# Half of each group's token rows turned on TensorE instead of by the transposing DMA, and five result buffers, in a kernel of a Mamba block gated by a mixture of experts

## The chip, the cores and the metric

The kernel runs on the 8 cores of one Trainium2 chip. Each core works on one of the 8 sequences of the batch (1024 tokens of 128 features) with a full copy of all weights, and no core waits for another. The metric is the device time of the slowest core in microseconds (us).

## The reference, cut to what matters

```python
x  = L0_attn_u                                  # (8, 1024, 128) float32
xn = layernorm(x)
s  = mamba2(xn; forward) and mamba2(xn[:, ::-1]; backward), averaged   # conv of 4 taps, selective scan, gate, norm
logits = xn @ router_w.T + expert_bias          # 160 experts
top_w, top_idx = top_k(sigmoid(logits), 8);  top_w = 2.5 * top_w / sum(top_w)
h  = silu(einsum('th,eih->eti', xn, w_gate))    # 64 inner features for each expert
moe = einsum('eti,ehi->th', h * combine, w_down) + silu(xn @ w_gate_shared.T) @ w_down_shared.T
out = x + s * silu(moe)
```

Every token goes to 8 of 160 experts. Only these are computed: the kernel sorts copies of the token rows by pair of experts, multiplies each block of rows by its pair's weights and adds the weighted results up per token.

## The kernel before, in words

The program is a row of stages with a barrier of all engines between them: routing, preparation, a first state-space stage (`run_ssm`, on the first quarter of the sequence), the experts (`run_experts`), the rest of the state-space work (`run_ssm` again) and the end (`write_out`).

**Before the experts.** GpSimd (POOL) writes the copies of the token rows to their places in the DRAM table `token_slots` with 64 indirect DMAs (L94). A row of that table has 256 float16 numbers, 512 bytes: the high and the low part of the 128 features. The rows of one pair of experts start at a multiple of 128, so that a block of 128 rows has one pair's weights. Four blocks, 512 rows, are a group (`GROUP` is 4, `GS` 512). How many groups have rows depends on the data of a core; each core reads the number (`total`) and leaves the loop two groups after the last one.

**The experts, the stage of the change.** Step g does this on each engine, in this order:

- SyncE (SP): a transposing DMA of group g+5 from `token_slots` into `x_t` (L1181), features on the partitions and tokens along the row; there are six such buffers (`NX`), and the wait is for the up-products that read the buffer last (`up_ready`).
- TensorE (PE): the up-products of group g, three float16 products for each of four blocks (L1236 to L1238); then the down-products of group g-2 (L1245, `LAG` is 2); every fifth step two products of the coming stage's convolution (L692).
- ScalarE (ACT): SiLU of group g out of PSUM (L1267), then the copy of the down result of group g-2 from PSUM into one of the `y` buffers (L1274). There are three (`NY`), so the copy waits until the store three groups back has landed (`stored`). L704 and L725 are parts of the convolution.
- VectorE (DVE): the mask of group g-1, four instructions that set rows outside a pair's half to zero (L1294); in three of five steps two taps of the convolution (L717).
- POOL: the store of the result of group g-2 into the same DRAM table (L1203).

Each engine takes its own instructions in order, so what stands behind a waiting one waits too. All buffers of the stage are pieces of one large tile, `gate_stage`, whose name the trace shows for `x_t`, `raw`, `hidden` and `y` alike.

**After the experts.** POOL fetches the result rows back by token with 64 indirect DMAs (L101), its memset of `rest` (L87) between two of them, while the state-space work runs. Then `write_out` weighs and adds the last rows (L1376) and writes the output.

## Time and profile before

| | before |
|---|---|
| runs, us | 341.14, 357.79, 348.19; median 348.19 |
| profiled execution, us | 342.55 |
| its span on the slowest core (core 3), us | 340.8 |
| spans of the other cores, us | 331.8 to 339.9 |
| busy share of the span | PE 54%, PEld 44%, DVE 66%, ACT 43%, POOL 61% |
| DMA | 53891 packets, 47.72 MB, mean 140 GB/s |
| the expert stage on core 3, us from the span's start | 150.4 to 232.1 |

The times of the profile are us from a core's first instruction. PE is the matmuls of TensorE, PEld its weight loads. A row's "idle before" says how long the engine had nothing to do and what ended that. The profiled execution's 342.55 us are the 340.8 us of the slowest core and 1.7 us around them.

### The profile page before, as it was taken

The numbers are of one execution on the slowest core, as the hardware profiler recorded it, in microseconds if no ns is written. First come the engines' busy times: TensorE is split into PE (matmuls) and PEld (weight loads), VectorE is DVE, ScalarE is ACT, GpSimd is POOL, SyncE is SP. The second block draws the span as 40 slices with busy tenths as digits, with TensorE's granted clock in tenths as the row PEclk, the third lists the DMA queues.
The fourth block names the chain that finished last, engine by engine and source line by source line (L and its number), as shares of the span: only waits on it lengthen the run. The fifth ranks groups of instructions, "written<-read, shape, count | busy, mean of one in ns | idle before, by whom it ended". The sixth has DMA issues, their size and how long they took to land. (4 is left out here: it accounts for less than half of the span.)

```text
span 340.8 us, 4960 instructions; the slowest of 8 cores (331.8 to 340.8 us)
## 1 busy us (share of the span) xinstructions
PE 185.6 (54%) x1261; PEld 150.7 (44%) x1261; DVE 226.2 (66%) x732; ACT 147.2 (43%) x367; POOL 208.3 (61%) x301
## 2 busy tenths in 40 slices
PE   0545241064769620008978889818898887881000
PEld 0425000052457510007867777606687686771000
DVE  1689778017878999603765674505999999665842
ACT  0530025646755610004656466424669877542300
POOL 3600378878988888840323243316878888887884
PEclk9997555555569975556999999985979997898555
DMA  6999459617931111129999999980111111113321
GB/s 203 285 361 321 169 166 320 267 38 249 338 131 38 40 38 40 38 62 182 202 174 268 219 236 209 205 170 27 45 40 39 47 40 38 47 41 87 87 59 31
DMA packets 53891, 47.72 MB, mean 140 GB/s; under 512 B 40580, under 2 KB 44036, under 8 KB 52836
## 3 DMA queue, kind: packets, MB, share of 16 engines
q1 hardware_dynamic: 45460, 30.51, 38.1%
q0 software_dynamic: 6256, 15.48, 14.7%
q10 hardware_dynamic: 2144, 1.37, 1.7%
q8 instruction: 13, 0.21, 0.3%
q14 instruction: 18, 0.15, 0.2%
HBM read 17.12 MB, written 21.32 MB: 113 GB/s over the span
## 5 line engine op out<-in xcount | busy, mean ns | idle before, releaser
L94 POOL DMA_INDIRECT token_slots<-x_parts,slot x64 | 70.1, 1096 | 42.6 <-issue 23.8
L101 POOL DMA_INDIRECT gate_stage<-token_slots,slot x64 | 62.0, 969 | 20.2 <-SPq L755 5.1
L1203 POOL DMA_DIRECT2D token_slots<-gate_stage x27 | 20.4, 755 | 57.3 <-ACT gate_stage L1274 57.3
L1294 DVE SCALAR_TENSOR_TENSOR gate_stage<-place,bound,gate_stage 128x128 f32<-128x128 f32 x112 | 31.6, 347 | 35.2 <-ACT gate_stage L1267 34.8
L1236 PE MATMUL ex_up_ps<-gate_stage,wg 128*128 128x128 f16 x116 | 23.9, 228 | 36.9 <-DMA gate_stage<-token_slots 32.5
L1267 ACT ACTIVATE gate_stage<-ex_up_ps,gate_back 128x512 f32<-128x512 f32 x29 | 20.0, 689 | 36.8 <-PE ex_up_ps L1238 36.8
L1245 PE MATMUL ex_y_ps<-wd,gate_stage 128*128 x216 | 31.0, 286 | 3.4 <-ACT gate_stage L1274 3.3
L1236 PEld LDWEIGHTS ex_up_ps<-gate_stage,wg 128*128 x116 | 11.5, 99 | 40.4 <-issue 39.3
L1245 PEld LDWEIGHTS ex_y_ps<-wd,gate_stage 128*128 128x128 f32 x216 | 26.1, 191 | 6.2 <-issue 4.3
L87 POOL MEMSET rest<- 128x256 f32 x88 | 28.6, 326 | 0.1
L1274 ACT ACTIVATE gate_stage<-ex_y_ps 128x512 f32<-128x512 f32 x27 | 16.2, 599 | 27.8 <-DMA token_slots<-gate_stage 26.7
L1036 DVE TENSOR_TENSOR_SCAN s_reach<-s_decay_ps,ident 128x512 f32<-128x512 f32 x16 | 19.5, 1216 | 12.4 <-PE s_decay_ps L849 11.8
L692 PE MATMUL s_u_ps<-xt,w_in 128*128 128x259 f32 x48 | 18.9, 532 | 11.5 <-DVE s_conv_sums L717 4.7
L1238 PE MATMUL ex_up_ps<-gate_stage,wg 128*128 128x128 f16 x116 | 24.0, 227 | 0.0
L1237 PE MATMUL ex_up_ps<-gate_stage,wg 128*128 128x128 f16 x116 | 23.6, 224 | 0.0
L739 DVE SCALAR_TENSOR_TENSOR zero<-code,picked 128x160 f32<-128x160 f32 x64 | 20.0, 381 | 0.0
L1376 DVE SCALAR_TENSOR_TENSOR moe<-gate_stage,pick_w,moe 128x128 f32<-128x128 f32 x32 | 11.2, 351 | 12.9 <-DMA gate_stage<-token_slots,slot 8.0
L717 DVE SCALAR_TENSOR_TENSOR picked<-s_u_ps,conv_w,picked 128x256 f32<-128x256 f32 x48 | 19.5, 474 | 0.0
L692 PEld LDWEIGHTS s_u_ps<-xt,w_in 128*128 128x128 f32 x48 | 10.6, 248 | 16.6 <-DVE s_conv_sums L717 6.2
L717 DVE SCALAR_TENSOR_TENSOR s_conv_sums<-s_u_ps,conv_w,s_conv_sums 128x256 f32<-128x256 f32 x24 | 10.1, 478 | 8.8 <-ACT s_conv_sums L704 8.6
L116 POOL TENSOR_TENSOR moe<-moe,gate_stage 128x128 f32<-128x128 f32 x32 | 15.1, 470 | 0.8 <-issue 0.3
L884 PEld LDWEIGHTS s_y_ps<-x_parts,s_score 128*128 128x128 f32 x96 | 13.5, 203 | 0.7
(234 smaller groups left out, 522.7 us busy)
## 6 DMA issues: line engine op xcount, KB each, us to landing
token_slots<-zero SPq DMA_DIRECT2D x18, 512.0 KB, 12.4
token_slots<-gate_stage POOLq DMA_DIRECT2D x27, 256.0 KB, 6.1
gate_stage<-in_w_gate_dram SPq DMA_DIRECT2D x4, 1280.0 KB, 13.2
wd<-in_w_down_dram SPq DMA_DIRECT2D x4, 1280.0 KB
token_slots<-x_parts,slot POOLq DMA_INDIRECT x64
gate_stage<-token_slots,slot POOLq DMA_INDIRECT x64
gate_stage<-token_slots SPq DMA_TRANSPOSE x34, 6.2
wg<-in_x_dram SPq DMA_DIRECT2D x2, 256.0 KB, 5.3
```

Source lines behind the costliest of these rows:

```text
L87: nc.gpsimd.memset(m.rest[:], 0.0).then_inc(m.rested, 1)
L94: nc.gpsimd.indirect_dma_start(out=m.dram.slots, out_offset=bass.IndirectOffsetOnAxis(ap=m.slot[:, k:k + 1], axis=0), in_=m.x_parts[:, k / ...
L101: nc.gpsimd.indirect_dma_start(out=m.fetched[:, k, :], out_offset=None, in_=m.dram.slot_out, in_offset=bass.IndirectOffsetOnAxis(ap=m.slot ...
L692: nc.tensor.matmul(self.u_ps[T % 2][:], m.w_in[:, d, cols], m.xt[:, at:at + SS + NCONV - 1], start=True, stop=True).then_inc(self.S["u_rea ...
L717: nc.vector.scalar_tensor_tensor(acc, self.u_ps[T % 2][:, at:at + SS], m.conv_w[:, d, g, tap:tap + 1], acc, ALU.mult, ALU.add).then_inc(se ...
L739: nc.vector.scalar_tensor_tensor(m.zero[:, NE * (k % hits):NE * (k % hits + 1)], m.code[:, k // TOP, :], m.code8[:, k:k + 1], m.picked[:, ...
L1203: pool.dma_start(rows(m.dram.slot_out, k), y[k % NY][:]).then_inc(stored[k % NY], 16)
L1236: nc.tensor.matmul(out, weights(m.wg_hi, at), xh, start=True, stop=False)
L1237: nc.tensor.matmul(out, weights(m.wg_hi, at), xl, start=False, stop=False)
L1238: last = nc.tensor.matmul(out, weights(m.wg_lo, at), xh, start=False, stop=True)
L1245: last = nc.tensor.matmul(y_ps[g % 2][:, P * c:P * (c + 1)], hidden[g % NHIDDEN][:, c, :], weights(m.wd, at), start=True, stop=True)
L1294: last = nc.vector.scalar_tensor_tensor(hidden[g % NHIDDEN][:, c, :], m.place[:], m.bound[:, n:n + 1], raw[g % NHIDDEN][:, c, :], ALU.is_l ...
```

## The change

In a group, the first two of the four blocks of rows (`TURNED` is 2) are still loaded by the transposing DMA, which now moves 256 rows. The other two are loaded as they stand by a plain DMA into one of four new buffers `x_in` (`NIN`). TensorE turns them with four 128x128 float16 transposes into PSUM (`xt_ps`, two buffers), and VectorE copies the 128x512 float16 result into the same `x_t` buffer. TensorE turns group g+1 ahead of the up-products of group g, and VectorE copies group g+1 ahead of the mask of group g-1. The up-products of a group now wait for both the transposing DMA and the copy.

The result buffers `y` are five instead of three. SP waits at the stage's end for the plain loads too.

So that there are semaphores enough, the two state-space stages share one set instead of having one each; the second stage's waits count on from the first's, and some that were left out at its start stand there now, all for counts reached in the first stage.

```diff
-LAG, NX = 2, 6
+LAG, NX, NIN = 2, 6, 4
+TURNED = 2
...
-        S = {n: sem(n) for n in names.split()}
+        S = m.ssm_sems
...
-                K, d = UPS * (s[0] - s_from) + j, j % 2
+                K, d = UPS * s[0] + j, j % 2
...
-        NY, NHIDDEN, CONV_STEP = 3, 3, 5
+        NY, NHIDDEN, CONV_STEP = 5, 3, 5
...
         x_t = [carve([2, GS], F16) for _ in range(NX)]
+        x_in = [carve([GROUP - TURNED, 2 * DM], F16) for _ in range(NIN)]
...
+        xt_ps = [ps(f"xt_ps{k}", [P, 2, P * (GROUP - TURNED)], F16) for k in range(2)]
...
-                    sp.dma_start_transpose(out=x_t[g % NX][:], in_=m.dram.slots[GS * g:GS * (g + 1), :]
+                    sp.dma_start_transpose(out=x_t[g % NX][:, :, 0:P * TURNED], in_=m.dram.slots[GS * g:GS * g + P * TURNED, :]
                                            ).then_inc(loaded[g % NX], 16)
 
+            def load_plain(g):
+                if g < NGROUPS:
+
+                    need(sp, S["turned"], g - NIN + 1)
+                    rest_of = m.dram.slots[GS * g + P * TURNED:GS * (g + 1), :].rearrange("(c p) d -> p c d", p=P)
+                    sp.dma_start(x_in[g % NIN][:], rest_of).then_inc(arrived[g % NIN], 16)
+
...
             for g in range(NX - 1):
                 load(g)
-            total = groups(sp, lambda g: load(g + NX - 1), LAG)
+                if g < NIN - 1:
+                    load_plain(g)
+
+            def step(g):
+                load_plain(g + NIN - 1)
+                load(g + NX - 1)
+
+            total = groups(sp, step, LAG)
...
+            def turn(g):
+                if g < NGROUPS:
+
+                    pe.wait_ge(arrived[g % NIN], 16 * (g // NIN + 1))
+                    need(pe, S["xt_copied"], g - 1)
+                    for c in range(GROUP - TURNED):
+                        for s in range(2):
+                            last = nc.tensor.transpose(xt_ps[g % 2][:, s, P * c:P * (c + 1)],
+                                                       x_in[g % NIN][:, c, DM * s:DM * (s + 1)], m.ident16[:])
+                    last.then_inc(S["turned"], 1)
+
...
                 pe.wait_ge(loaded[g % NX], 16 * (g // NX + 1))
+                pe.wait_ge(S["xt_copied"], g + 1)
                 need(pe, S["silu_done"], g - 1)
...
             def step(g):
+                turn(g + 1)
                 up(g)
...
             pe.wait_ge(m.down_loaded, 16 * NCH)
+            turn(0)
             total = groups(pe, step, LAG)
...
+            def copy_turned(g):
+                if g < NGROUPS:
+                    dve.wait_ge(S["turned"], g + 1)
+                    need(dve, S["up_ready"], g - NX + 1)
+                    nc.vector.tensor_copy(x_t[g % NX][:, :, P * TURNED:], xt_ps[g % 2][:]).then_inc(S["xt_copied"], 1)
+
             def step(g):
+                copy_turned(g + 1)
                 mask(g - 1)
...
+            copy_turned(0)
             total = groups(dve, step, LAG)
```

**The start of the expert stage on TensorE.** `ex_x_loaded0` counts the transposing loads of a buffer, `ex_x_arrived` the plain ones, `ex_xt_copied` VectorE's copies. Before:

```order
116 L1139 TENSOR_LOAD total [waits down_loaded]
117 L1139 ISA x2
118 L1227 TENSOR_LOAD pair_row
119 L1236 ISA [waits ex_x_loaded0]
120 L1236 MATMUL ex_up_ps<-gate_stage,wg 128x128
```

With the change, in the same place:

```order
116 L1242 MATMUL ex_xt_ps<-ident,gate_stage 128x128 [waits ex_x_arrived0,down_loaded]
117 L1242 MATMUL ex_xt_ps<-ident,gate_stage 128x128 x3
118 L1140 TENSOR_LOAD total
119 L1140 ISA x2
120 L1242 MATMUL ex_xt_ps<-ident,gate_stage 128x128 [waits ex_x_arrived1]
121 L1242 MATMUL ex_xt_ps<-ident,gate_stage 128x128 x3
122 L1255 TENSOR_LOAD pair_row
123 L1265 ISA [waits ex_xt_copied,ex_x_loaded0]
124 L1265 MATMUL ex_up_ps<-gate_stage,wg 128x128
```

The transposes of groups 0 and 1 now stand ahead of the first up-product, which so comes behind the plain load of group 1.

**The same place on SyncE**, which issues the loads. Before:

```order
15 L1181 DMA_TRANSPOSE gate_stage<-token_slots 128x2x512 [waits scattered,more_zeroed]
16 L1181 DMA_TRANSPOSE gate_stage<-token_slots 128x2x512 x4
17 L1139 TENSOR_LOAD total
18 L1139 ISA x2
19 L1181 DMA_TRANSPOSE gate_stage<-token_slots 128x2x512
20 L1181 DMA_TRANSPOSE gate_stage<-token_slots 128x2x512 [waits ex_up_ready] x17
```

With the change:

```order
15 L1182 DMA_TRANSPOSE gate_stage<-token_slots 128x2x256 [waits scattered,more_zeroed]
16 L1190 DMA gate_stage<-token_slots 128x2x256
17 L1182 DMA_TRANSPOSE gate_stage<-token_slots 128x2x256
18 L1190 DMA gate_stage<-token_slots 128x2x256
19 L1182 DMA_TRANSPOSE gate_stage<-token_slots 128x2x256
20 L1190 DMA gate_stage<-token_slots 128x2x256
21 L1182 DMA_TRANSPOSE gate_stage<-token_slots 128x2x256 x2
22 L1140 TENSOR_LOAD total
23 L1140 ISA x2
24 L1190 DMA gate_stage<-token_slots 128x2x256
25 L1182 DMA_TRANSPOSE gate_stage<-token_slots 128x2x256
26 L1190 DMA gate_stage<-token_slots 128x2x256 [waits ex_turned]
```

Each step has two loads of 256 rows where it had one of 512. In a step the plain load of group g+3 stands ahead of the transposing load of group g+5, and behind that of group g+4, which waited for the up-products of group g-2.

**The copies of results on ScalarE**, from the fifth group on. `ex_y_stored` counts the landed stores of a result buffer. Before:

```order
108 L1267 ACTIVATE gate_stage<-ex_up_ps,gate_back 128x512 [waits ex_masked,ex_up_ready]
109 L1274 ACTIVATE gate_stage<-ex_y_ps 128x512 [waits ex_y_stored2,ex_y_ready]
110 L1267 ACTIVATE gate_stage<-ex_up_ps,gate_back 128x512 [waits ex_masked,ex_up_ready]
111 L1274 ACTIVATE gate_stage<-ex_y_ps 128x512 [waits ex_y_stored0,ex_y_ready]
112 L1267 ACTIVATE gate_stage<-ex_up_ps,gate_back 128x512 [waits ex_masked,ex_up_ready]
```

With the change:

```order
108 L1298 ACTIVATE gate_stage<-ex_up_ps,gate_back 128x512 [waits ex_masked,ex_up_ready]
109 L1305 ACTIVATE gate_stage<-ex_y_ps 128x512 [waits ex_y_stored0,ex_y_ready]
110 L1298 ACTIVATE gate_stage<-ex_up_ps,gate_back 128x512 [waits ex_masked,ex_up_ready]
111 L1305 ACTIVATE gate_stage<-ex_y_ps 128x512 [waits ex_y_stored1,ex_y_ready]
112 L1298 ACTIVATE gate_stage<-ex_up_ps,gate_back 128x512 [waits ex_masked,ex_up_ready]
```

The order on ScalarE is the same; what a copy waits for is the store of five groups back, not of three.

## Rows read from the trace of the kernel before

**Rows 1.** Span and granted TensorE clock of each core.
```profile
core 0: 339.9 us, clock 0.759
core 3: 340.8 us, clock 0.773
```

**Rows 2.** The fetches after the stage: cores 0 and 3; ns min/median/max, first to last start.
```profile
L101 POOL DMA_INDIRECT gate_stage<-token_slots,slot x64: 949/957/1172, 232.0 to 334.0; - x64
...
L101 POOL DMA_INDIRECT gate_stage<-token_slots,slot x64: 949/957/1172, 232.1 to 335.0; - x64
```

**Rows 3.** First up-product of each block, cores 0 and 3; four blocks are a group.
```profile
L1236 PE MATMUL ex_up_ps<-gate_stage,wg x124: 218/224/314, 152.1 to 223.4; 128*128 128x128 f16 x124
...
L1236 PE MATMUL ex_up_ps<-gate_stage,wg x116: 219/219/314, 154.6 to 221.1; 128*128 128x128 f16 x116
```

**Rows 4.** Who waited for whom on core 3, 160 to 222 us: total, times, longest.
```profile
ACT gate_stage L1274 <- DMA token_slots<-gate_stage: 21.7, 13, 3.7
```

**Rows 5.** Timeline of stores and result copies, core 3: start, us, idle before.
```profile
172.83 0.75 POOL L1203 DMA_DIRECT2D token_slots<-gate_stage  x1 [1.84 <-ACT gate_stage L1274]
...
182.08 0.60 ACT L1274 ACTIVATE gate_stage<-ex_y_ps 128x512 f32<-128x512 f32 x1 [2.79 <-DMA token_slots<-gate_stage]
```

**Rows 6.** DMA queues and issues of core 3, 160 to 220 us: packets, MB, share; last column us to landing.
```profile
q1 hardware_dynamic: 28624, 7.11, 86.5%
q0 software_dynamic: 1840, 6.03, 33.3%
...
gate_stage<-token_slots SPq DMA_TRANSPOSE x28, 6.6
```

**Rows 7.** The same for 151 to 159 us, when only the transposing loads run.
```profile
q1 hardware_dynamic: 5276, 1.31, 92.3%
```

**Rows 8.** The same for 310.5 to 316 us, a plain load of 1024 rows of 512 bytes.
```profile
q1 hardware_dynamic: 1040, 0.52, 32.9%
```

**Rows 9.** The same for 170 to 180 us, the transposing loads.
```profile
gate_stage<-token_slots SPq DMA_TRANSPOSE x5, 8.1
```

**Rows 10.** Timeline of TensorE, two steps without a wait.
```profile
178.65 1.04 PE L692 MATMUL ex_u_ps<-xt,w_in 128*128 128x259 f32 x4
179.53 0.22 PE L1236 MATMUL ex_up_ps<-gate_stage,wg 128*128 128x128 f16 x1
...
180.19 1.11 PE L1245 MATMUL ex_y_ps<-wd,gate_stage 128*128 x8
181.14 0.22 PE L1236 MATMUL ex_up_ps<-gate_stage,wg 128*128 128x128 f16 x1
```

**Rows 11.** Timeline of VectorE, back to back.
```profile
199.48 0.87 DVE L717 SCALAR_TENSOR_TENSOR ex_conv_sums<-ex_u_ps,conv_w,ex_conv_sums 128x256 f32<-128x256 f32 x2
200.27 1.13 DVE L1294 SCALAR_TENSOR_TENSOR gate_stage<-place,bound,gate_stage 128x128 f32<-128x128 f32 x4
201.31 0.87 DVE L717 SCALAR_TENSOR_TENSOR ex_conv_sums<-ex_u_ps,conv_w,ex_conv_sums 128x256 f32<-128x256 f32 x2
```

**Rows 12.** VectorE out of PSUM elsewhere, by form: count, busy us, mean ns.
```profile
L1046 DVE TENSOR_TENSOR s_score<-s_reach,s_gx_ps 128x512 f32<-128x512 f32 x16 | 10.8, 676 | 0.0
...
L418 DVE COPY bound<-rt_table_ps 128x256 f32<-128x256 f32 x1 | 0.4, 425 | 1.0 <-PE rt_table_ps L284 1.0
```

**Rows 13.** The stage's start: timelines of SyncE's queue and of TensorE.
```profile
150.45 6.63 SPq L1181 DMA_TRANSPOSE gate_stage<-token_slots  x5
...
154.62 0.28 PE L1236 MATMUL ex_up_ps<-gate_stage,wg 128*128 128x128 f16 x1 [32.55 <-DMA gate_stage<-token_slots]
```

**Rows 14.** The plain loads of x at the kernel's start.
```profile
DMA to landing us min/median/max: 3.7/5.3/7.0
```

**Rows 15.** All stores of the stage: cores 0 and 3.
```profile
L1203 POOL DMA_DIRECT2D token_slots<-gate_stage x29: 750/750/822, 159.0 to 226.4; - x29
...
L1203 POOL DMA_DIRECT2D token_slots<-gate_stage x27: 750/750/822, 161.9 to 226.3; - x27
```

**Rows 16.** Busy time, core 3: PE, PEld, DVE, ACT, POOL, granted clock, DMA share, GB/s.
```profile
160.00:220.00 60.00, 52.47 (x517) 45.25 (x516) 39.16 (x131) 35.49 (x67) 18.86 (x25) 1.00 1.21 221
```

33 lines of the change are left out of this document (18 added, 15 removed).

## The prediction, made before the changed kernel was run

> **What bounds the kernel now.** Read first the spans and clocks by core [rows 1]: core 0 and core 3 are the two longest, and they differ in their work. Then the rows of the fetches [rows 2]. From the first fetch to the end core 0 takes 339.9 - 232.0 = 107.9 us and core 3 takes 340.8 - 232.1 = 108.7. Nothing in that part is touched but the numbers that waits count to, all reached long before, so I cost the shared semaphores at nothing, and what the expert stage gains or loses arrives at the end in full. The stage is the only place to price.
>
> Its pace comes from the first product of each block [rows 3]. Core 0 has 124 of them, 31 groups; they run from 152.1 to 223.4 us, of which the last group's own blocks take some 0.6, so a group takes (71.3 - 0.6) / 30 = 2.36 us. Core 3: 29 groups, (66.5 - 0.8) / 28 = 2.35.
>
> Who sets that pace is in the waits [rows 4]: the copy of a result out of PSUM waited 21.7 us of 62 for the store of three groups back to land. One case in the timeline [rows 5]: the store issued at 172.83 lets the copy start at 182.08, 9.25 us for three groups. ScalarE's SiLU stands behind the waiting copy, the mask behind that, the down-product behind the mask. TensorE looks busy (52.5 of 60 us, [rows 16]), but it has slack, below.
>
> Behind that stands the DMA. From 160 to 220 us its load is above one [rows 16], queue 1 (loads) alone 86.5%, queue 0 (stores) 33.3% [rows 6]. Alone, the transposing loads use 92.3% of 8 us for 5276 packets [rows 7]: 22.4 ns of an engine for 256 bytes, and with the 1056 packets of a load, 1.48 us a group on 16 engines. A store is 33.3% of 60 us over 25, 0.80. Together 2.28, just under the pace of 2.36. So removing the buffers' wait alone would give at most 0.08 us a group by this count: both halves of the change are needed.
>
> **The prices after the change, for one group.**
>
> *DMA.* Half the transposing packets: 0.74 us. The plain half is 256 packets of 512 bytes and their 16 small ones. Such a load later in the kernel used 32.9% of 5.5 us for 1040 packets [rows 8], 27.8 ns each, so 272 x 27.8 / 16 = 0.47. With the store 0.80: 2.01 us instead of 2.28. If a plain row cost what a transposing one does, the sum would stay 2.28; that is the upper end. The Trainium skill ("Advanced Engine Details and Errata", X-Bar Transpose) says that transposing DMAs are as fast as regular ones; by it this half of the change removes nothing. The rows disagree so far: 512 bytes are 44.8 ns transposed against 27.8 plain, though from different stretches.
>
> *TensorE.* A step with nothing to wait for takes 181.14 - 179.53 = 1.61 us [rows 10]; the convolution before it took 179.53 - 178.65 = 0.88 and comes every fifth step, 0.18. The change adds four float16 transposes. I price them as the products of the same shape in that step, which start 0.055 us apart (12 of them fill the 180.19 - 179.53 = 0.66 us up to the down-products [rows 10]), 0.22; the upper end is one record's 0.22 us without overlap for each, 0.88. The work has the shape of the former, so 0.22: the floor is 2.01 (2.67 at the upper end, which has its share in rival 3).
>
> *VectorE.* Back to back, a mask takes 201.31 - 200.27 = 1.04 and a pair of taps 200.27 - 199.48 = 0.79 [rows 11], the latter in three of five steps: 1.51. The new copy reads 512 float16 numbers of PSUM per partition. An instruction over as many elements out of PSUM took 676 ns, a plain copy with as many bytes (256 float32) 425 [rows 12]. Less the 0.08 by which a record overlaps the next one (0.87 against 0.79), that is 0.60 or 0.35. I take the first, since it has as many elements: the floor is 2.11. It is the highest of the three.
>
> *ScalarE.* SiLU and copy are 0.68 and 0.60 as before, and with five buffers a landing of 9.25 us is spread over five groups, 1.85. This wait is under the other floors; where a landing is later than 5 x 2.15 = 10.7 it would come back.
>
> *SyncE.* Five transposing issues took 6.63 us [rows 13], 1.33 each. Half of that and about 0.5 for a plain one are less than 1.33 in a step of 2.1 us, so it costs nothing; if an issue cost 1.33 whatever its size, it would be 1.8, still covered.
>
> I take 2.15 us a group: VectorE's floor and a little for waits. For core 0: 30 x (2.36 - 2.15) = **-6.3 us**. For core 3: 28 x 0.20 = -5.6.
>
> *The start.* The first up-product came 4.2 us after the first load was issued [rows 13]. It now stands behind the transposes of group 1, whose plain load is SyncE's fourth: issued after two half transposing and one plain, 1.33 + 0.5 = 1.8 us, landing 3.7 us later at the least [rows 14] (5.5 at the 5.3 of the middle row, later still), then four transposes at the low clock and a semaphore, 0.5: 6.0 us instead of 4.2. **+1.9 us** with the issue's own start; ends +1 and +3.5.
>
> *The end.* On core 0 the last store is issued 226.4 - 223.4 = 3.0 us after the last block [rows 3, 15] and the first fetch follows 5.6 later [rows 2]. Products, down-products, copy and semaphores make about 2.5 without a wait for a buffer, and a store lands a little sooner with fewer packets beside it, 0.3: **-0.8 us**. On core 3 the last copies did wait: 5.2 becomes 2.5, and 5.8 becomes 5.3, -3.2.
>
> Sum for core 0: 339.9 - 6.3 + 1.9 - 0.8 = 334.7. Core 3: 340.8 - 5.6 + 1.9 - 3.2 = 333.9. Core 0 ends last. With the 1.7 us that the profiled execution has around its span: 336.4 against 342.55, 1.8% less. The median of the runs shown, 348.19, is 5.6 us above that execution and the fastest run, 341.14, just under it; my sum stands to the execution and the fastest run.
>
> **Rivals.**
>
> 1. *The copy is packed, and everything drops to the next floor.* Were it 0.35, VectorE's floor would be 1.86 and TensorE and DMA would set 2.01, say 2.03: 30 x 0.33 = -9.9, and 339.9 - 9.9 + 1.9 - 0.8 + 1.7 = 332.8. The Trainium skill ("VectorE: DVE Perf Modes", What auto-detection actually checks) says that two elements go through per cycle if every tensor is 16-bit with step 1, which these are; by it this is the case. No row here shows a 16-bit read of PSUM. Against it: three engines at the same floor seldom run without waiting for each other. Chance 0.25.
>
> 2. *Plain rows are no cheaper.* DMA stays at 2.28 a group. Then 2.28 to 2.35: -2.4 to -0.3, and 340.3 to 342.4. For it: the load is above one [rows 16], all cores do this at once, and two kinds of transfer now share one queue. Chance 0.20.
>
> 3. *TensorE waits for the plain load* (slower than before). The transposes of group g+1 stand ahead of the up-products of group g in TensorE's one queue, so a late plain load stops everything, though its rows are not needed until a step later. The load of group G is issued after the up-products of G-5 and after one transposing issue (0.7); it is needed before those of G-1, three steps and a down-product (1.0) on. With p for a step and L from issue to landing: 3p + 1.0 = 0.7 + L + 0.2, p = (L - 0.1) / 3. It decides from L = 6.6, and makes a step longer than before from L = 7.2. Transposing loads landed after 6.6 us in the median from 160 to 220 [rows 6], and after 8.1 in the worst stretch [rows 9]. At 8.1 p is 2.67: 30 x 0.31 = +9.3, and 339.9 + 9.3 + 1.9 - 0.8 + 1.7 = 352.0. Against it: each load is half as large, nothing was in a hurry before (five groups ahead), and a load with an empty DMA took 3.7 [rows 14]. Transposes that do not overlap, 2.67 a group, would end in the same place. Chance of either 0.08.
>
> 4. *The granted clock falls.* It was 1.00, 2.4 GHz, from 160 to 220 [rows 16]. At 1.2 GHz TensorE's floor doubles to 4.0, and the kernel would take 30 x 1.7 = 51 us more. Since TensorE idles less than before, I give it 0.02.
>
> **How the numbers follow.** The forecast has 0.45. Its own range goes with a group of 2.10 to 2.22 us, 334.9 to 338.5, and with the start's ends 334 to 340. The line of 2% is at 335.7 (342.55 x 0.98), and about 2% is what a measurement of this kernel can tell from no change. Of the forecast's 0.45 I put 0.19 under that line. Faster by over 2%: 0.19 + 0.25 = 0.44. Within: 0.26 + 0.20 = 0.46. Slower: 0.08 + 0.02 = 0.10. Low end: rival 1 with the floors at 2.00 and a start of +1: 331, and 330.5 for the end. High end: rival 2 at 342.4, and some us for the scatter that puts the median of the runs above the profiled execution: 345.
>
> **What would show it.** In the changed profile the copy out of `ex_xt_ps` is near 0.68 us (0.43 for rival 1), VectorE is the fullest engine from 160 to 215 us, and it waits little. ScalarE's result copies wait almost nothing for stores. The first products of blocks are 2.1 to 2.2 us a group apart, the first one 6 us after the first load's issue. Plain packets of 512 bytes take about 28 ns; 40 or more speaks for rival 2. TensorE waiting for a DMA ahead of its transposes after the first group is rival 3. The forecast is wrong if the load of the DMA engines stays what sets the pace, or if the part behind the first fetch is no longer 108 us long.

## The result, and the profile after

The changed kernel takes 347.63 us in the median (345.29 to 362.40, 21 runs) where the kernel before, on the same chip, takes 343.39 (340.55 to 357.79, 21 runs). The ratio is 1.0149, 95% interval 1.0121 to 1.0177: 1.5% slower, where 1.8% faster was forecast. The time lies outside the range of 330.5 to 345.

The ratios rest on undisturbed runs; in the profiled executions of the changed kernel and of e2, e5, e8, e9, e10, e12 and e16 some cores of one die were disturbed (here behind the stage: that part takes 118.0 and 121.8 us on cores 4 and 5, 107 to 108 on the six others), so their totals, 355.9 us here, are not compared. Spans and clocks by core, to be held against [rows 1]:

```profile
core 0: 343.9 us, clock 0.780
core 1: 336.2 us, clock 0.775
core 2: 336.9 us, clock 0.777
core 3: 340.3 us, clock 0.770
...
core 5: 354.2 us, clock 0.773
```

The first up-product of each block, the stores and the fetches of core 0 (count, ns min/median/max, first and last start), the rows that answer to [rows 3, 15, 2]:

```profile
L1265 PE MATMUL ex_up_ps<-gate_stage,wg x124: 219/219/314, 157.1 to 228.9; 128*128 128x128 f16 x124
...
L1220 POOL DMA_DIRECT2D token_slots<-gate_stage x29: 750/750/822, 166.2 to 231.3; - x29
...
L102 POOL DMA_INDIRECT gate_stage<-token_slots,slot x64: 949/958/1078, 236.6 to 338.0; - x64
```

31 groups: (71.8 - 0.8) / 30 = 2.37 us a group, against 2.36 before. Read on core 0 alone, the pace is as it was. Over all cores it is not: before, the paces of cores 0 to 7 were 2.35, 2.20, 2.45, 2.35, 2.34, 2.25, 2.22, 2.22 us; after, all lie between 2.35 and 2.40. The cores that ran at 2.2 lost most. The whole stage, from the first load to the first fetch, is 3.1 us longer in the mean of the cores (83.0 against 79.9); the ratio stands for 5 us, and two profiled executions do not locate the rest. From the last store to the first fetch it is 236.6 - 231.3 = 5.3 us, and 107.3 us from there to the end.

Who waits for whom on core 0 from 160 to 222 us (total, times, longest), against [rows 4]:

```profile
DVE gate_stage L1333 <- PE ex_xt_ps L1242: 16.7, 17, 3.6
ACT gate_stage L1298 <- PE ex_up_ps L1267: 15.8, 22, 2.8
ACT gate_stage L1305 <- PE ex_y_ps L1274: 8.6, 21, 0.5
PEld ex_up_ps L1265 <- issue: 3.6, 9, 0.9
```

The 21.7 us that ScalarE's copy waited for stores are gone. The other engines now wait for TensorE. The busy times of that stretch (PE, PEld, DVE, ACT, POOL; granted clock, DMA share, GB/s) against [rows 16], and the DMA queues and issues against [rows 6]:

```profile
160.00:220.00 60.00, 57.72 (x622) 51.15 (x621) 47.17 (x154) 36.88 (x66) 18.11 (x24) 0.98 1.03 219
```

```profile
q1 hardware_dynamic: 21986, 7.08, 65.1%
q0 software_dynamic: 1791, 5.90, 37.0%
...
token_slots<-gate_stage POOLq DMA_DIRECT2D x24, 256.0 KB, 4.2
gate_stage<-token_slots SPq DMA_DIRECT2D x27, 128.0 KB, 3.7
gate_stage<-token_slots SPq DMA_TRANSPOSE x28, 4.4
```

The relief of the DMA is real and larger than forecast: 27 groups' loads used 86.5% of 60 us before, 1.92 us a group; now 27.5 use 65.1%, 1.42, and the DMA's share of the stretch falls from 1.21 to 1.03. A transposing load lands after 4.4 us instead of 6.6. It did not shorten the kernel, since TensorE has records in 57.7 of 60 us.

What TensorE does is in two stretches of its timeline (start, length). First a step in which it waits for nothing, from one first up-product to the next:

```profile
184.37 0.39 PE L1242 MATMUL ex_xt_ps<-ident,gate_stage 128*128 128x128 f16 x4
184.59 0.22 PE L1265 MATMUL ex_up_ps<-gate_stage,wg 128*128 128x128 f16 x1
...
186.21 0.39 PE L1242 MATMUL ex_xt_ps<-ident,gate_stage 128*128 128x128 f16 x4
186.43 0.22 PE L1265 MATMUL ex_up_ps<-gate_stage,wg 128*128 128x128 f16 x1
```

A step is 186.43 - 184.59 = 1.84 us against 1.61 [rows 10], and the four transposes take 184.59 - 184.37 = 0.22 of it: that term of the forecast was exact. But of the 30 steps on core 0, counted from 0, only three are as short (11, 12 and 16). Here is a usual one and, from the view of line 1255 in those microseconds (count, ns min/median/max, first and last start), what stands in TensorE's queue before the last row:

```profile
216.38 0.22 PE L1265 MATMUL ex_up_ps<-gate_stage,wg 128*128 128x128 f16 x1
...
218.18 0.39 PE L1242 MATMUL ex_xt_ps<-ident,gate_stage 128*128 128x128 f16 x4
218.71 0.23 PE L1265 MATMUL ex_up_ps<-gate_stage,wg 128*128 128x128 f16 x1
```

```profile
L1255 PEldq TENSOR_LOAD <-pair_row x1: 607/607/607, 217.8 to 217.8; - x1
```

This step is 2.33 us. Every second group TensorE's sequencer reads eight pair numbers from SBUF into registers (line 1227 before, 1255 after). That takes 0.6 us, and the next up-product starts 0.9 us after the read does. Nothing runs beside it but what was queued. The short step above has such a read in it as well, at 185.0 us:

```profile
L1255 PEldq TENSOR_LOAD <-pair_row x1: 587/587/587, 185.0 to 185.0; - x1
```

There it costs nothing. That step stands right behind two products of the convolution, which take 0.88 us, so that the sequencer can run ahead and products are still queued while it reads; this reason is inferred from where the short steps stand, and no run tests it by itself. Behind a read that does hold TensorE up the up-products then start less densely: the first ones of a group's four blocks spread over 214.82 - 214.05 = 0.77 us in such a step, 0.50 in an undisturbed one. So on core 0 every step from 18 on takes 2.25 to 2.40 us, with a read in it or without. The kernel before has the same reads; on its slower cores they lay in part beside waits.

The start on core 0, SyncE's queue and TensorE's first work, against [rows 13]:

```profile
150.13 1.33 SPq L1182 DMA_TRANSPOSE gate_stage<-token_slots  x1
151.51 0.55 SPq L1190 DMA_DIRECT2D gate_stage<-token_slots  x1
152.12 1.20 SPq L1182 DMA_TRANSPOSE gate_stage<-token_slots  x1
153.37 0.58 SPq L1190 DMA_DIRECT2D gate_stage<-token_slots  x1
...
156.23 0.61 PE L1242 MATMUL ex_xt_ps<-ident,gate_stage 128*128 128x128 f16 x4 [1.70 <-DMA gate_stage<-token_slots]
157.14 0.28 PE L1265 MATMUL ex_up_ps<-gate_stage,wg 128*128 128x128 f16 x1 [0.30 <-issue]
```

The issue of half as many rows still holds SyncE for 1.2 us, so the plain load of group 1 is issued 3.2 us after the first load, and the first up-product comes 157.1 - 150.1 = 7.0 us after it.

### The profile page after: what moved, and what is told of

It reads as the page before. It is cut to its first block and busy times, and to the rows that moved or that the text cites. A ratio compares the mean times of both kernels' runs of the same rounds, so it can differ in the third digit from the quotient of the medians.

```text
span 354.2 us, 5414 instructions; the slowest of 8 cores (336.2 to 354.2 us)
## 1 busy us (share of the span) xinstructions
PE 193.9 (55%) x1405; PEld 158.2 (45%) x1405; DVE 238.0 (67%) x767; ACT 150.7 (43%) x369; POOL 208.4 (59%) x302
## 5 line engine op out<-in xcount | busy, mean ns | idle before, releaser
L1333 DVE COPY gate_stage<-ex_xt_ps 128x512 f16<-128x512 f16 x31 | 13.1, 421 | 34.4 <-PE ex_xt_ps L1242 34.4
L1325 DVE SCALAR_TENSOR_TENSOR gate_stage<-place,bound,gate_stage 128x128 f32<-128x128 f32 x116 | 32.7, 343 | 0.0
L1274 PE MATMUL ex_y_ps<-wd,gate_stage 128*128 x224 | 32.0, 286 | 0.0
L1242 PE MATMUL ex_xt_ps<-ident,gate_stage 128*128 128x128 f16 x124 | 12.7, 228 | 34.9 <-DMA gate_stage<-token_slots 34.9
L1274 PEld LDWEIGHTS ex_y_ps<-wd,gate_stage 128*128 128x128 f32 x224 | 27.1, 191 | 2.3 <-issue 0.2
L1242 PEld LDWEIGHTS ex_xt_ps<-ident,gate_stage 128*128 128x128 f16 x124 | 9.7, 102 | 36.8 <-issue 33.5
L1265 PE MATMUL ex_up_ps<-gate_stage,wg 128*128 128x128 f16 x120 | 24.7, 227 | 2.5 <-issue 1.1
L1267 PE MATMUL ex_up_ps<-gate_stage,wg 128*128 128x128 f16 x120 | 24.7, 227 | 0.0
L1266 PE MATMUL ex_up_ps<-gate_stage,wg 128*128 128x128 f16 x120 | 24.3, 224 | 0.0
L117 POOL TENSOR_TENSOR moe<-moe,gate_stage 128x128 f32<-128x128 f32 x32 | 15.0, 468 | 15.3 <-ACT gate_stage L124 14.8
L1305 ACT ACTIVATE gate_stage<-ex_y_ps 128x512 f32<-128x512 f32 x28 | 16.7, 598 | 10.4 <-PE ex_y_ps L1274 10.4
```

Source lines behind the costliest of these rows:

```text
L1242: last = nc.tensor.transpose(xt_ps[g % 2][:, s, P * c:P * (c + 1)], x_in[g % NIN][:, c, DM * s:DM * (s + 1)], m.ident16[:])
L1265: nc.tensor.matmul(out, weights(m.wg_hi, at), xh, start=True, stop=False)
L1266: nc.tensor.matmul(out, weights(m.wg_hi, at), xl, start=False, stop=False)
L1267: last = nc.tensor.matmul(out, weights(m.wg_lo, at), xh, start=False, stop=True)
L1274: last = nc.tensor.matmul(y_ps[g % 2][:, P * c:P * (c + 1)], hidden[g % NHIDDEN][:, c, :], weights(m.wd, at), start=True, stop=True)
L1325: last = nc.vector.scalar_tensor_tensor(hidden[g % NHIDDEN][:, c, :], m.place[:], m.bound[:, n:n + 1], raw[g % NHIDDEN][:, c, :], ALU.is_l ...
```

## The experiments

My theory (A): the changed kernel runs at TensorE's own stream of instructions, 1.84 us of products, 0.18 of convolution (0.12, as it turned out below) and about 0.35 for the reads; the kernel before has the same stream at 2.15 and a loaded DMA just above it. Rivals: VectorE's copy, the wait for plain loads, the number of buffers. Ratios are to the kernel before on the same chip. In the table the pace is worked out as above, "first product" counts from the first transposing load's issue, "gap" is from the last store to the first fetch (medians of the eight cores), and the stage is from the first transposing load to the first fetch (mean of the cores), all in us of one profiled execution.

| kernel | ratio, 95% interval | first product | pace | gap | stage |
|---|---|---|---|---|---|
| before | 1 | 4.4 | 2.30 | 5.3 | 79.9 |
| changed | 1.0149 (1.0121 to 1.0177) | 6.9 | 2.37 | 5.1 | 83.0 |
| e1_ny5 | 0.9976 (0.9920 to 1.0032) | 4.0 | 2.16 | 8.8 | 78.2 |
| e2_turned_ny3 | 1.0115 (1.0073 to 1.0157) | 7.0 | 2.38 | 5.1 | 83.3 |
| e3_before_once | 0.9938 (0.9873 to 1.0003) | 4.4 | 2.17 | 10.2 | 79.1 |
| e4_turned_once | 0.9992 (0.9945 to 1.0040) | 7.9 | 2.19 | 6.3 | 80.2 |
| e5_ny5_four | 1.0001 (0.9955 to 1.0048) | 4.0 | 2.26 | 8.1 | 81.4 |
| e6_turned_four | 1.0140 (1.0075 to 1.0206) | 7.7 | 2.41 | 5.1 | 84.5 |
| e7_half_loaded | 0.9678 (0.9642 to 0.9714) | 2.8 | 2.14 | 5.2 | 72.6 |
| e8_plain_first | 1.0132 (1.0043 to 1.0222) | 3.6 | 2.51 | 5.1 | 83.2 |
| e9_short_copy | 1.0138 (1.0076 to 1.0201) | 7.2 | 2.43 | 5.2 | 85.0 |
| e10_turned_one | 1.0132 (1.0073 to 1.0191) | 7.1 | 2.40 | 5.4 | 84.8 |
| e11_turned_split | 1.1056 (1.0993 to 1.1119) | 8.0 | 3.38 | 4.6 | 113.7 |
| e12_split_act | 1.0966 (1.0887 to 1.1045) | 5.2 | 3.39 | 4.6 | 111.4 |
| e14_act_start | 1.0049 (0.9996 to 1.0103) | 4.7 | 2.45 | 5.2 | 83.3 |
| e15_ny5_only_needed | 0.9889 (0.9847 to 0.9932) | 4.0 | 2.15 | 4.8 | 75.1 |
| e16_only_needed | 0.9990 (0.9942 to 1.0037) | 4.2 | 2.26 | 4.7 | 76.9 |
| e17_turned_only_needed | 1.0037 (0.9995 to 1.0079) | 7.2 | 2.32 | 4.7 | 81.6 |
| e18_act_only_needed | 1.0013 (0.9961 to 1.0064) | 4.5 | 2.35 | 4.7 | 80.0 |

### The buffers alone, and the change without them (e1, e2)

```diff
-        NY, NHIDDEN, CONV_STEP = 3, 3, 5
+        NY, NHIDDEN, CONV_STEP = 5, 3, 5
```

> The kernel before with five result buffers and nothing else. Theory A (TensorE's instruction stream sets the least step: 2.20 us a group before, 2.35 with the turning; stores only add to that on some cores): no copy waits for a store, all cores step at about 2.20 us, the slow cores lose 4 to 5 us and 1 to 3 more at the end, so the kernel takes about 336 us, 1.5 to 2% less than before. Theory B (the DMA sets the pace, 2.28 us a group): the step stays at 2.28 or above and the time within 1% of before. Theory C (waits for result buffers are the only bound): well under 2.2 us a group.

> The changed kernel with three result buffers again. Theory A: TensorE's stream at 2.35 us a group already hides most of the store's landing, which is shorter with the lighter DMA; the time is that of the changed kernel or up to 1% more. Rival (the five buffers carry a gain that the turning hides): 2% or more above the changed kernel.

With five buffers alone TensorE reaches its own pace on seven of eight cores. Core 1 (first up-products, stores, fetches), and the DMA queue 1 and the transposing loads from 219 to 230 us:

```profile
L1236 PE MATMUL ex_up_ps<-gate_stage,wg x116: 219/219/314, 155.8 to 216.7; 128*128 128x128 f16 x116
...
L1203 POOL DMA_DIRECT2D token_slots<-gate_stage x27: 750/750/822, 163.4 to 219.1; - x27
...
L101 POOL DMA_INDIRECT gate_stage<-token_slots,slot x64: 949/957/1092, 229.5 to 331.4; - x64
```

```profile
q1 hardware_dynamic: 3123, 0.77, 63.2%
...
gate_stage<-token_slots SPq DMA_TRANSPOSE x2, 9.6
```

(60.9 - 0.8) / 28 = 2.15 us a group, but the first fetch comes 229.5 - 219.1 = 10.4 us after the last store, with transposing packets still moving. What the pace gained, the end gave back. In the changed kernel the two extra buffers give nothing that can be measured: the intervals of its ratio with three and with five overlap.

### The reads of pair numbers (e3, e4, e5, e6, e11)

e3 (on the kernel before with five buffers) and e4 (on the changed one) read the numbers of two groups once and use them for all groups, so that later products take wrong weights; e5 and e6 read sixteen for four groups.

```diff
-                if g % 2 == 0:
+                if g == 0:
...
-                    offsets[g], offsets[g + 1] = at[:GROUP], at[GROUP:]
+                    for n in range(NGROUPS + 1):
+                        offsets[n] = at[GROUP * (n % 2):GROUP * (n % 2 + 1)]
```

> The kernel before with five result buffers, and the pair numbers of the weights are read by TensorE's sequencer once, for the first two groups, and used for all groups, so the weights of the later ones are wrong ones; every product is still made. Theory A: without the read of 0.6 us and its drain in every second step the sequencer's floor falls by about 0.4 us a group to 1.8, and the next bound shows: 1.9 to 2.1 us a group, 3 to 8 us less than with five buffers alone. Theory B: 2.28 us a group, the same as with five buffers alone.

> The changed kernel with the pair numbers read once, as in the run before this one (weights of later groups wrong, all products made). Theory A: the step falls from 2.35 to the sum of TensorE's own work, 2.0 to 2.05 us a group, some 9 to 10 us less than the changed kernel, about 337. Theory B (the loads or the DMA set the step): 2.3 us a group and no change.

> The kernel before with five result buffers, TensorE's sequencer reading its pair numbers once for four groups in place of once for two (same numbers, half as many reads). Theory A (before, the DMA's backlog is the bound, TensorE's instruction stream lies right beneath it): the pace between the first products of groups falls by at most 0.05 us from the 2.15 to 2.17 us of the kernel with five buffers alone, the gap from the last store to the first gather stays at 8 to 11 us, and the time is within 0.7% of the kernel before (ratio 0.993 to 1.000). Rival B (the stream is the bound of the kernel before too): each read saved gives 0.4 to 0.5 us of every four groups, 0.1 us a group, some 3 us in all, ratio 0.990 or less, with the gap at the end unchanged.

> The changed kernel with TensorE's pair numbers read once for four groups in place of once for two. Theory A (TensorE's instruction stream is the bound of the changed kernel at 2.36 us a group): reading once for all took 0.19 us a group and 1.5% away; half of the reads gone gives half of it, pace 2.25 to 2.28 us, and the ratio to the kernel before falls from 1.015 to 1.004 to 1.009 (345 to 347 us). Rival B (a read costs by its length, so one of 16 numbers costs twice one of 8; or the gain of the last run came from something else): pace 2.33 to 2.38 us, ratio 1.012 to 1.018.

In the changed kernel the reads are worth 1.5%: 1.0149 without the edit, 0.9992 with it. Two first up-products of e4, of groups 25 and 26 on core 0:

```profile
213.56 0.22 PE L1266 MATMUL ex_up_ps<-gate_stage,wg 128*128 128x128 f16 x1
...
215.40 0.22 PE L1266 MATMUL ex_up_ps<-gate_stage,wg 128*128 128x128 f16 x1
```

All its steps from 24 on take these 1.84 us, where the changed kernel takes 2.33 to 2.38: there a read costs about 1 us in its two steps. Over the whole stage the pace falls only from 2.37 to 2.19, because TensorE now waits for loads (core 2, 160 to 216 us):

```profile
PEld ex_xt_ps L1242 <- DMA gate_stage<-token_slots: 4.9, 7, 1.6
PE ex_xt_ps L1242 <- DMA gate_stage<-token_slots: 3.5, 5, 1.4
```

The DMA engines need not be the reason. SyncE's queue is nearly full in e4: on core 2 its issues add up to 55 of the 59 us from 157 to 216. One step of it:

```profile
203.04 1.19 SPq L1182 DMA_TRANSPOSE gate_stage<-token_slots  x1
204.37 0.49 SPq L1190 DMA_DIRECT2D gate_stage<-token_slots  x1
204.90 1.27 SPq L1182 DMA_TRANSPOSE gate_stage<-token_slots  x1
```

At 1.86 us for the two issues of a step, and one of about 2 us now and then, the issuing is close to TensorE's 1.84 and may itself be the next limit of the changed kernel. Whether it or the DMA engines delay the loads is not separated.

On the kernel before with five buffers the same edit gives 0.4% (0.9976 to 0.9938, within the intervals), and the gap grows to 10.2 us: the pace stays as it was (2.16 and 2.17) and TensorE waits for loads instead.

e5 missed both its expectations in the pace (2.26 where 2.10 to 2.17 was expected) and e6 came out as its rival B, by which a read costs by its length. The rows of all reads on core 0 in e6 and in e11 (two numbers at a time); those of the changed kernel, eight numbers, take 0.59 us at the least:

```profile
L1255 PEldq TENSOR_LOAD <-pair_row x8: 1107/1146/1859, 156.2 to 223.6; - x8
```

```profile
L1275 PEldq TENSOR_LOAD <-pair_row x64: 532/538/1232, 154.0 to 259.6; - x64
```

Two numbers take 0.53 us at the least, eight 0.59, sixteen 1.11: sixteen cost as much as two reads of eight, so nothing is saved, and two cost nearly as much as eight. So e11, which has four times the reads, should lose much, and does:

```diff
             for c, at in enumerate(offsets.pop(g)):
...
+                    if c % 2 == 0:
+                        read(g + LAG + 1, c // 2)
```

> The changed kernel with the same pair numbers read, but two at a time behind the first and third down-product of each group, one group ahead, in place of eight at once ahead of every second group's up-products. A read of 8 took 0.60 us and one of 16 took 1.12, so one of 2 should take 0.15 to 0.25, and a down-product takes 0.22 us on TensorE, behind which the sequencer could do it. Theory A (the reads cost the pace 0.19 to 0.35 us a group because TensorE runs empty behind them): pace falls to 2.18 to 2.28 us, ratio to the kernel before 0.999 to 1.007. Rival B (the sequencer has no time left beside the products' instructions): each read costs its whole time wherever it stands, two of 0.2 us a group, pace 2.36 to 2.50, ratio 1.015 to 1.025.

It is 10.6% slower; both expectations were far off. It does give a price of a read without anything removed, if one of two numbers costs what one of eight does: three reads more in two groups cost 2 x (3.38 - 2.37) = 2.02 us, 0.67 each, 0.34 us a group. Theory A adds 1.61 + 0.18 + 0.34 = 2.13 (e1, e7 and e15 show 2.14 to 2.16) and 1.84 + 0.18 + 0.34 = 2.36 (the changed kernel shows 2.37). One term is too high and one too low: the convolution stands in only four steps of the stage (0, 5, 10 and 15), which is 4 x 0.88 / 30 = 0.12 us a group. What is left, 2.14 - 1.61 - 0.12 = 0.41 in e7 and 2.37 - 1.84 - 0.12 = 0.41 in the changed kernel, is the same in both. It is the reads, with the thinner products behind them, and the slow first step (3.5 us on core 0; the granted clock was 0.52 from 157 to 162 us).

### What the DMA holds (e7)

Only the first 256 rows of a group are loaded; blocks 2 and 3 take the columns of blocks 0 and 1, so half of the rows is left out of the result.

```diff
-        sp.dma_start_transpose(out=x_t[g % NX][:], in_=m.dram.slots[GS * g:GS * (g + 1), :]
+        sp.dma_start_transpose(out=x_t[g % NX][:, :, 0:P * 2], in_=m.dram.slots[GS * g:GS * g + P * 2, :]
```

> The kernel before with five result buffers and only the first 256 of each group's 512 token rows loaded, by the transposing DMA; the products of blocks 2 and 3 take the columns of blocks 0 and 1 instead, so that the other half of the rows is left out of the result. No turning, no copy, no plain load: the DMA's relief without anything added on TensorE or VectorE. Theory A (before, the DMA is the bound and TensorE's stream lies right beneath it at 2.15 us): pace 2.13 to 2.18 us on every core, the gap from the last store to the first gather falls to 5 to 6 us from the 8 to 10 of five buffers alone, ratio 0.975 to 0.988. Rival B (the DMA's backlog is the stores', not the loads'): the gap stays at 7 us or more and the ratio is 0.992 to 1.000. Rival C (what slows the changed kernel is the smaller, more frequent transposing issue on SyncE): here the pace would be 2.3 us or more.

The pace is 2.13 to 2.17 on every core and the gap 5.2, as by theory A; the gain, 3.2%, is larger than its range. The profile has 7.3 us less in the stage (72.6 against 79.9), 2.1%, and 1.6 of them are the earlier first product; what the ratio shows beyond that is not located. Core 2's queue of loads from 160 to 216 us:

```profile
q1 hardware_dynamic: 14759, 3.56, 39.8%
```

This is what relief of the DMA is worth when TensorE pays nothing for it; at 0.80 us of loads a group it is over twice the relief of the change, so an upper end. The smaller transposing issue slows nothing here (rival C).

### VectorE's copy, and the size of the turned part (e9, e10)

e9 copies 8 of 256 columns per half (blocks 2 and 3 use the columns of 0 and 1, half of the rows left out); e10 has `TURNED = 3`, one block turned.

> The changed kernel with VectorE's copy cut to 8 of its 256 columns; the products of blocks 2 and 3 take the columns of blocks 0 and 1, so that half of the rows is left out of the result. All transfers, all turnings on TensorE and the hand-overs stay. Theory A (TensorE's own instructions set the pace: turning 0.22 us, reading the pair numbers some 0.35 us a group): pace unchanged at 2.33 to 2.40 us, ratio to the kernel before 1.011 to 1.018. Rival B (the chain turning, copy on VectorE, products is what a step waits for): the copy's 0.35 us comes off part of the steps, pace 2.15 to 2.28, ratio 0.995 to 1.006.

> The changed kernel with one block of four turned on TensorE in place of two (384 rows by the transposing load, 128 plainly). Theory A (TensorE's stream sets the pace, each turned block adds 0.1 us a step, and the DMA is relieved by half as much): undisturbed step 1.73 us, pace 2.24 to 2.30 us, gap from the last store to the first gather 5.2 to 7 us, first product still 6.5 to 7 us after the first load's issue since SyncE's issues stay as many and as long; ratio to the kernel before 1.000 to 1.009. Rival B (the turning costs a fixed amount a step, by its hand-overs): pace 2.33 or more, ratio 1.012 to 1.018.

e9 stays at 1.0138: the length of VectorE's copy is not what a step waits for (the hand-over itself stayed in). Its row in the changed kernel:

```profile
L1333 DVE COPY gate_stage<-ex_xt_ps x32: 411/424/425, 154.6 to 228.0; 128x512 f16<-128x512 f16 x32
```

e10's undisturbed step is 1.73 us, as theory A expected (1.61, 1.73, 1.84 for none, one and two blocks). But its pace, 2.35 to 2.50, and its ratio, 1.0132, are those of rival B, a fixed cost a step. From group 18 on, where the loop's steps stand under conditions and no convolution is left, the median core takes 2.19 us a step in e7 and e15 (no block turned), 2.33 in e10 (one) and 2.34 in the changed kernel (two). So there turning costs some 0.15 us, and one block about as much as two. That the products of theory A add up for two blocks is thus in part luck. I have not separated whether the fixed part is the sequencer's time for the extra waits or something else; it stays open.

### The start (e8, e12, e14)

e8 issues the three plain loads ahead of the five transposing ones on SyncE. e14 issues them on ScalarE's queue, e12 does the same on top of e11.

```diff
+            act.wait_ge(m.more_zeroed, 16 * (ZCHUNKS - ZFIRST))
+            act.wait_ge(m.scattered, 16 * SCATTERS)
+            for g in range(NIN - 1):
...
+                act.dma_start(x_in[g % NIN][:], rest_of).then_inc(arrived[g % NIN], 16)
```

> The changed kernel with one edit in the stage's prologue: SyncE issues the three plain loads first and the five transposing ones after them, in place of alternating. Theory A (each issue of a transposing load holds SyncE 1.2 us whatever its size, a plain one 0.6, and the first product waits for the plain load of group 1 being issued fourth and turned): the first product comes 5.3 to 6.2 us after the first load's issue in place of 7.0, all else the same, so ratio to the kernel before 1.010 to 1.013 against 1.015 of the changed kernel. Rival B (the first product waits for something else, such as the transposing load's landing): 6.8 us or more, and with the first transposing load issued 1.8 us later it might be 7.5 us; ratio 1.015 to 1.019.

> As the kernel with the reads two at a time, and the first three plain loads issued on ScalarE's queue, so that SyncE issues only the five transposing ones ahead of the loop. Theory A (the start is set by SyncE's issues, 1.2 us for each transposing load whatever its size): the first product comes 4.5 to 5.5 us after the first load's issue in place of 7.0 and the second group is not late either, so 1.5 to 2.5 us less than the kernel with the split reads alone, ratio to the kernel before 0.993 to 1.002. Rival B (the landing of the transposing loads behind the earlier stage's transfers sets the start, or what is gained at the start is lost to a wait for the second or third group's load): within 0.2% of the kernel with split reads alone.

> The changed kernel with one edit: the first three plain loads are issued on ScalarE's queue, so that SyncE issues the five transposing ones alone ahead of the loop; reads of the pair numbers as in the changed kernel. Theory A (the start is SyncE's issues, the rest is TensorE's own stream and stays): first product 4.9 to 5.5 us after the first transposing load's issue in place of 7.0, pace 2.35 to 2.40 us, gap at the end 5.2 us, ratio to the kernel before 1.006 to 1.011. Rival B (what is gained at the start is given back at the second and third group, as with the plain loads issued first): ratio 1.013 to 1.017.

In e8 the first product comes 3.6 us after the first transposing load, but that is itself issued behind the plain ones (1.45 us on core 2), and the second and third steps last 3.2 to 4.7 us (cores 2, 3 and 5): the stage is as long as before the edit, and the ratio's interval is too wide to tell its two expectations apart. e12 is far from both of its expectations, since the reads of e11 are in it; against e11 its first product comes 2.8 us sooner, its stage is 2.3 us shorter and its ratio lower by 0.009, with intervals that overlap: by the profile the start's gain is kept at that slow pace. In e14 the first product is 2.2 us sooner, and the profile shows it given back (core 2):

```profile
148.08 6.54 SPq L1182 DMA_TRANSPOSE gate_stage<-token_slots  x5
155.76 0.41 SPq L1190 DMA_DIRECT2D gate_stage<-token_slots  x1
```

The fourth group's plain load is issued 7.7 us after the first load, and TensorE's steps 1 and 2 take 3.41 and 3.42 us. On core 2 the fourth group starts 14.8 us after the first load's issue in e14 and 14.7 in the changed kernel. The stage is 83.3 us against 83.0. The ratio, 1.0049, says 1% better, against the profile; e18 below was made for that.

### Loads that nothing reads (e15 to e18), and a kernel that beats both

SyncE runs five groups ahead and stops when the others do, so it loads five groups that nothing multiplies. In these kernels a load has the condition under which TensorE uses it.

```diff
-                for n in range(max(0, g - 1), min(g + NX, NGROUPS)):
+                for n in range(max(0, g - 1), min(g + 1, NGROUPS)):
...
-            total = groups(sp, lambda g: load(g + NX - 1), LAG)
+            total = groups(sp, lambda g: load(g) if g >= NX - 1 else None, LAG)
```

> The kernel before with five result buffers, and SyncE loading only the groups that TensorE multiplies (a core's count and two more), where before it loads five further ones that nothing reads; the loads' places in the program stay in order, only their conditions change. In the kernel with five buffers alone TensorE's pace was 2.15 us a group, but the first gather came 6.5 to 10.4 us after the last store, in which 3351 transposing packets still moved on core 1. Theory A (what is late at the end is the backlog of transposing loads): the gap falls to 4.5 to 6 us, pace stays 2.14 to 2.20, the stage is 3 to 4 us shorter than with five buffers alone, ratio to the kernel before 0.982 to 0.992. Rival B (the gap is the stores' own landing): gap 7 us or more, ratio 0.993 to 1.001.

> The kernel before with three result buffers and the unread loads left out as above. Theory A: the wait for stores keeps the pace at 2.20 to 2.35 us on most cores, but the last 10 us run with fewer transfers; the gap is 4.5 to 5.5 in place of 5.0 to 6.9, ratio 0.990 to 0.998. Rival B (no backlog where the buffers' wait throttles the stage): ratio 0.998 to 1.002.

> The changed kernel with the unread loads left out, both kinds. Theory A (its DMA has no backlog, its pace is TensorE's own stream at 2.36): pace unchanged, gap 4.5 to 5.2 us in place of 5.1, ratio to the kernel before 1.010 to 1.016. Rival B (the unread loads hold the changed kernel back as well): ratio 1.005 or less.

> As the changed kernel with unread loads left out, and the first three plain loads issued on ScalarE's queue. In the run with that edit alone the first product came 2.2 us sooner (4.7 us after the first load's issue), but the second and third steps took 3.4 us each, since the fourth group's plain load stood behind five transposing issues on SyncE. Theory A (given back at the third group, as the profile showed): time within 0.3% of the kernel with the unread loads left out alone. Rival B (the ratio 1.005 measured there is real): 0.5% or more below it.

e15, core 1 (fetches, transposing loads):

```profile
L101 POOL DMA_INDIRECT gate_stage<-token_slots,slot x64: 949/957/1169, 223.0 to 324.1; - x64
...
L1181 SPq DMA_TRANSPOSE gate_stage<-token_slots x29: 1223/1488/3522, 151.0 to 203.5; - x29
```

e1 issued 34 transposing loads there, the last at 220.0 us; e15 issues 29, the last at 203.5. The gap falls from 8.8 to 4.8 us with the median pace unchanged, so the late end of e1 was the backlog of unread loads and not the stores (rival B falls). Not every core is free of waits for loads: cores 3, 7 and 6 step at 2.21, 2.27 and 2.40 us, and core 6 waits 4.8 us in all for loads. The kernel is 1.1% faster than before (0.9889, 0.9847 to 0.9932): five buffers without unread loads beat both kernels. With three buffers (e16) the same edit gives nothing measurable: there the wait for stores holds TensorE back, and the loads keep up. Alone the two edits measure 0.2% (e1) and 0.1% (e16), neither clear of zero, the pair 1.1%. The pair and e1 ran on different chips and their intervals just touch; that the pair is better than e1 rests on the stage as well, 75.1 us against 78.2.

For the changed kernel (e17) I expected 1.010 to 1.016, and it is 1.0037, in the range of its rival B. Its profile shows less: the stage is 81.6 us against 83.0, 1.4 us or 0.4%, with 0.4 us less at the end, 0.05 us less a group and a first product 0.3 us later. Part of the difference may lie between the chips of the two comparisons; I can't say more. e18 is 0.24% under e17, within its 0.3% (A), and 1.6 us shorter in the stage, so the start is worth between nothing and 0.5%. Even with both edits the changed kernel stays behind e15.

## Why the prediction was wrong, point by point

- **The pace** is the step that failed, by two of its floors. The 2.15 was VectorE's floor of 2.11 and a little for waits. With the copy at 0.42 us a record instead of 0.68 that floor is 1.86, as under rival 1, and sets nothing: VectorE is busy for 47.2 of 60 us, TensorE for 57.7. And TensorE's floor, put at 1.61 + 0.18 + 0.22 = 2.01 from products alone, came out at about 2.36. The step of [rows 10] does have a read in it:

```profile
L1227 PEldq TENSOR_LOAD <-pair_row x1: 756/756/756, 179.8 to 179.8; - x1
```

But the step stands right behind the convolution, where a read costs nothing, and the forecast took it for all steps. Reads and what they drag along are worth 0.34 to 0.41 a group over the stage, 0.5 from group 24 on (e4, e7, e11). The forecast of 2.15 was 0.22 below what came: 30 x 0.22 = 6.6 us on core 0, most of the miss. The same floor for the kernel before, 2.13, would have shown that cores at 2.20 had nothing to gain and 0.16 to lose.
- **Which cores were read.** Cores 0 and 3 ran at 2.36, and the forecast took them for the kernel. Four others ran at 2.20 to 2.25; after the change they run at 2.35 to 2.40 like the rest. "TensorE looks busy, but it has slack" was true for 0.2 us a group.
- **The DMA** was right in direction and under-sized: 1.92 to 1.42 us a group for the loads, where 1.48 to 1.21 was the sum. The packets were priced from two quiet stretches, 22.4 ns for 256 bytes transposed and 27.8 for 512 plain [rows 7, 8]; from 160 to 220 us they took 29.6 in the kernel before (core 3) and 37.0 in the changed one (core 0). That the two halves of the change were both needed was wrong for the buffers: in the changed kernel they give nothing that can be measured (e2).
- **VectorE.** Rival 1's price for the copy was right (0.42 us a record; 0.43 was its sign), and its next floor was not (e9: the copy's length did not matter). The rule of the Trainium skill ("VectorE: DVE Perf Modes", What auto-detection actually checks) is borne out by the rows: a copy of 512 float16 numbers took 424 ns where one of 256 float32 numbers took 425 [rows 12].
- **Rival 2** had near the right pace for the wrong reason: plain rows are cheaper, if by less than forecast. In the changed kernel (core 0, 160 to 220 us) the 13810 packets of 256 bytes of the transposing loads took 21.6 ns in the mean, 43 for 512 bytes, and the 6912 plain packets of 512 bytes took 37.0. The Trainium skill's "Advanced Engine Details and Errata", X-Bar Transpose, says that transposing DMAs are as fast as regular ones, and expects about 90% of a copy's bandwidth of them. Here the transposing packets moved a byte at 37.0 / 43.2 = 86% of the plain ones' speed, near that, and the plain one is a seventh cheaper.
- **Rival 3** did not occur: TensorE waited about 0.3 us in all for DMAs from 160 to 220 us on cores 0 and 2, 0.9 on core 5. **Rival 4** neither: the granted clock was 0.98 in the stretch shown, and 1.00 in each ten microseconds of it from 170 us on.
- **SyncE** was costed with an issue that scales with its size; the upper end, 1.33 us whatever the size, was nearly the right one (1.2). In the steady state of the changed kernel it costs nothing, as said; at the start it does, and it comes close again as soon as TensorE is faster (e4).
- **The start** came at 7.0 us after the first issue instead of 6.0, and core 0 had 4.6 before instead of core 3's 4.2: +2.4 where +1.9 stood, within the ends.
- **The end** was right: last block to first fetch 236.6 - 228.9 = 7.7 us, forecast 7.8. So was the part behind, 107.3 us.

Core 0's sum again: 334.7 forecast; pace +6.6, start +0.5, end -0.1, part behind -0.6, and 2.6 because this execution reached its first load at 150.1 instead of 147.5 us: 343.7, against a span of 343.9.

## What to carry to other kernels

Take an engine's floor from the whole of its instruction stream over a full period, register reads included, and check it by one core that waits for nothing; a step picked because it looks clean can be one in which a recurring cost happens to be hidden. Read all cores before calling a wait the bound: here half of them already stood within 0.12 us of the next floor, and work moved from the DMA to TensorE landed on it. Before relieving a loaded queue with another engine's work, look for transfers that nobody needs: dropping them, with the buffers, gave 1.1% where this change lost 1.5%.

## What the runs showed of the hardware

- A read of registers from SBUF on TensorE's queue took, at the least, 0.53 us for two numbers (e11), 0.59 for eight and 1.11 for sixteen (e6). It cost TensorE nothing behind the convolution's products, and about 1 us from group 24 on (the changed kernel against e4).
- A transposing DMA of 256 rows of 512 bytes holds SyncE 1.2 us (the timeline of the start; 1.22 in the median of core 0), one of 512 rows 1.22 at the least and 1.49 in the median (e15's row above); a plain one of 256 rows 0.38 at the least and 0.58 in the median (the changed kernel, core 0).
- TensorE's float16 transposes start 0.055 us apart among products, and the granted clock was 1.00 from 170 us on. The Trainium skill ("TensorE: Matmul & The Clock Gate", Part 4: PE-mode transpose) says that transposes don't engage the full clock; among this many products the trace shows no loss.
